# A first stage in halves: layer-norm factors by half of the tokens, the scores' chain before the last sum, a row load in the next stage

**Profiler page.** One profiled execution on the slowest core, in us unless ns is written; L12 is line 12 of the kernel. 1 busy time (PEld: TensorE's weight loads), 2 busy tenths in 40 slices (PEclk: granted clock), 3 DMA queues, 4 the chain that ended last, 5 costly groups with the idle time before them and its releaser, 6 DMA issues.

```text
span 709.9 us, 17212 instructions
## 1 busy us (share of the span) xinstructions
PE 615.6 (87%) x5932; PEld 528.0 (74%) x5932; DVE 569.5 (80%) x1421; ACT 465.6 (66%) x734; POOL 298.4 (42%) x415
## 2 busy tenths in 40 slices
PE   3527899999999999695999999989999989999980
PEld 3415788888888888594788888868787877788870
DVE  4759988988988987788988878796978887757494
ACT  2949887787887883358866674737776546665540
POOL 3312244353543410220031136475766617777771
PEclk9958999999999999997999999999999999999996
DMA  9984789989989910000050041020100115442345
GB/s 164 82 86 40 72 69 88 81 80 90 81 80 97 78 17 0 0 1 17 1 76 17 1 124 43 23 84 27 35 21 12 57 43 144 125 130 65 119 168 162
DMA packets 48946, 47.87 MB, mean 67 GB/s; under 512 B 7493, under 2 KB 42133, under 8 KB 48885
## 3 DMA queue, kind: packets, MB, share of 16 engines
q0 software_dynamic: 22464, 25.08, 31.5%
q1 hardware_dynamic: 25270, 20.44, 11.5%
q10 hardware_dynamic: 1152, 1.57, 0.8%
HBM read 84.74 MB, written 12.66 MB: 137 GB/s over the span
## 4 chain that ended last, share of the span: by engine, by line
PE 45%; issue 3%; ACT 2%; DVE 1%; POOL 1%; DMA 1%; POOLq 0%; DVEq 0%; ACTq 0%
PE PS L1292 30%; PE PS L1731 5%; PE PS L1705 5%; PE PS L1699 1%; PE PS L1674 1%; POOL ys L1647 1%; PE PS L1725 1%; PE PS L1319 1%; ACT work L253 1%; DVE X L1887 1%; DMA V<-ys 1%; PE PS L489 0%; ACT work L1337 0%; DMA ys<-work,mask 0%; PE PS L503 0%
## 5 line engine op out<-in xcount | busy, mean ns | idle before, releaser
L1292 PE MATMUL PS<-V,work 128*128 128x258 f16 x4048 | 456.1, 274 | 35.7 <-DVE work L1183 18.1
L1292 PEld LDWEIGHTS PS<-V,work 128*128 128x128 fp8e4 x4048 | 392.4, 98 | 97.6 <-issue 44.0
L253 ACT ACTIVATE work<-s_row,s_big 128x512 uint8<-128x512 f32 (+1 forms) x268 | 211.7, 862 | 77.1 <-DVE work L1178 70.7
L1178 DVE TENSOR_TENSOR work<-mask,work 128x512 uint32<-128x512 uint32 x128 | 95.0, 742 | 59.3 <-PE PS L1292 46.2
L245 DVE TENSOR_SCALAR work<-s_row,neg_s 128x512 uint8<-128x512 f32 (+1 forms) x244 | 140.3, 577 | 1.5 <-ACT s_row L905 1.5
L210 POOL DMA_DIRECT2D raw<-in_adj x128 | 70.6, 556 | 124.1 <-DVE turned L219 105.6
L1200 DVE TENSOR_TENSOR work<-mask,work 128x512 uint32<-128x512 uint32 x126 | 93.8, 744 | 0.1
L579 POOL DMA_INDIRECT xs<-mask x56 | 62.5, 1115 | 33.3 <-DVE mask L571 16.7
L1337 ACT ACTIVATE work<-PS,AC 128x258 f32<-128x258 f32 x128 | 51.9, 475 | 36.1 <-PE PS L1292 32.2
L1487 POOL TENSOR_TENSOR work<-work 128x258 f32<-128x258 f32 x56 | 44.5, 804 | 71.6 <-ACT work L1337 68.2
L228 ACT ACTIVATE mask<-turned 128x2048 uint16 (+2 forms) x36 | 61.6, 1714 | 10.6 <-DVE turned L219 10.6
(11 more groups left out here) (213 smaller groups left out, 575.9 us busy)
## 6 DMA issues: line engine op xcount, KB each, us to landing
raw<-in_adj POOLq DMA_DIRECT2D x128, 128.0 KB, 6.3
mask<-xs SPq DMA_DIRECT2D x70, 64.5 KB, 1.9
s_row<-s_rows SPq DMA_DIRECT2D x14, 256.0 KB, 3.2
V<-ys SPq DMA_DIRECT2D x7, 512.0 KB, 4.7
X<-in_x SPq DMA_DIRECT2D x8, 256.0 KB, 4.9
mask<-in_L_ffn_W SPq DMA_DIRECT2D x2, 1024.0 KB
out_x<-X ACTq DMA_DIRECT2D x24, 64.0 KB
xs<-raw SPq DMA_DIRECT2D x2, 516.0 KB
```

The costliest lines, as they stand in the source:

```text
L253: last = nc.scalar.activation(gate8[j % 2][:, :, s], s1_row[:, w % 2, :], ACT.Relu, scale=BIG, bias=s2_big[:, SUB * j + s:SUB * j + s + 1])
L1178: nc.vector.tensor_tensor(m1, adj_w, gate8[j % 2].rearrange("p i s -> p (i s)").bitcast(U32), ALU.bitwise_and).then_inc(m1_ready, 1)
L1292: last = nc.tensor.matmul(acc(ib, m), lhs[:, s, ib * P:ib * P + P], V[m][:, SUB * j + s, :], start=(j == 0 and s == 0), stop=(j == PANELS ...
```

**Timings so far.**

| what | us |
|---|---|
| profiled execution, its own time | 711.62 |
| its span in the trace | 709.9 |
| node stage 0: first operation to VectorE's last | 0.4 to 46.6 |
| attention 0: its first operation on VectorE | 51.2 |
| node stage 1: its first to VectorE's last | 294.0 to 327.0 |
| busy in 16 to 35 us (19 us): VectorE, ScalarE, TensorE | 15.06, 16.13, 10.67 |
| DMA engines busy in 0 to 16, 16 to 35, 35 to 56 us | 97%, 92%, 74% |

**Computes.**

```python
def _layernorm(x, axis=-1, eps=1e-05):
    m = jnp.mean(x, axis=axis, keepdims=True)
    v = jnp.var(x, axis=axis, keepdims=True)
    return (x - m) / jnp.sqrt(v + eps)
...
    def _L0_gnn_ref(node, adj, W, a):
        h = node @ W
        s1 = h @ a[:Fdim, 0]
        s2 = h @ a[Fdim:, 0]
        e = jax.nn.leaky_relu(s1[:, None] + s2[None, :], negative_slope=0.01)
        e = jnp.where(adj > 0, e, jnp.float32(NEG_INF))
        att = jax.nn.softmax(e, axis=1)
        return h + att @ node
...
    x = x + _L0_gnn_ref(_layernorm(x, axis=-1), adj, L0_gnn_W, L0_gnn_a)
    x = x + _L0_ffn_ref(_layernorm(x, axis=-1)[None], L0_ffn_weight, L0_ffn_bias)[0]
    x = x + _L1_gnn_ref(_layernorm(x, axis=-1), adj, L1_gnn_W, L1_gnn_a)
    x = x + _L1_ffn_ref(_layernorm(x, axis=-1)[None], L1_ffn_Wg, ...)[0]
```

**Change tried.** In node stage 0 the factors are worked out for each half of the tokens by itself: the second half's statistics stand between the first and the second part of the first half's factors, and `add(1)` between those of the second half's. The order of `turn`, `add` and `settle` follows (turn first, settle after odd panels), and the Sqrt table is loaded at the start. The last `add` stands behind the scores' chain, next to the first gates. In both node stages TensorE multiplies for the largest s2 before it turns s1, the Exp table is loaded at another place, and ScalarE copies the turned s1 after the exponentials; SyncE no longer waits for the store of s1 in the stage, but loads row 1 at the start of the attention, into the place from which s1 was stored. The rest of `norm_stats` gets the slice `t` in the same way as the lines shown.

```diff
@@ -258,7 +259,7 @@
-        def norm_stats(dve, tag, tmp, root_ready, var_ready):
+        def norm_stats(dve, tag, tmp, root_ready, var_ready, t=slice(0, TILES), between=None):
...
@@ -270,21 +271,23 @@
-            nc.vector.tensor_tensor(mean[:], stats[:, :, 1], stats[:, :, 4], ALU.add)
...
-            nc.vector.tensor_scalar(tmp[:, 0, :], tmp[:, 0, :], 1.0 / F, EPS, ALU.mult, ALU.add).then_inc(var_ready, 1)
+            nc.vector.tensor_tensor(mean[:, t], stats[:, t, 1], stats[:, t, 4], ALU.add)
...
+            nc.vector.tensor_scalar(tmp[:, 0, t], tmp[:, 0, t], 1.0 / F, EPS, ALU.mult, ALU.add).then_inc(var_ready, 1)
+            if between:
+                between()
             dve.wait_ge(root_ready, 1)
-            link(nc.vector.reciprocal(rstd[:], tmp[:, 2, :]))
+            link(nc.vector.reciprocal(rstd[:, t], tmp[:, 2, t]))
...
@@ -651,7 +654,8 @@
             x_T = [take([PW]) for _ in range(2)]
             tmp = [take([4, TILES]) for _ in range(1 + layer)]
             warg = take([3, TILES])
-            s1_T = take([P])
+            s1_T = s1_row[:, 1, 0:P]
             neg_mr = take([TILES])
             spare = take([2])
             W_in = take([2, F])
...
@@ -747,10 +751,6 @@
                 sp.wait_ge(s1T_in, 1)
                 sp.dma_start(s1_rows[layer], s1_T[0:TILES, :]).then_inc(rows_out, 16)
-                sp.wait_ge(rows_out, 16)
-                sp.wait_ge(rows_loaded[layer], 16)
-                sp.dma_start(s1_row[:, 1, :], row(layer, 1)).then_inc(rows_loaded[layer], 16)
             @block.gpsimd
             def _(pool):
@@ -825,14 +825,13 @@
                         last = nc.tensor.matmul(products(q)[:, s, 0:rhs.shape[1]], x_T[q % 2][:, s * P:s * P + P],
                                                 rhs, start=True, stop=True)
                     last.then_inc(prod_done, 1)
-                pe.wait_ge(s12_scaled, 1)
-                nc.tensor.transpose(PS[0:TILES, 6, 0:P], S12[:, 0, :], ident[:]).then_inc(s1T_done, 1)
                 pe.wait_ge(pmax, 1)
                 nc.tensor.matmul(PS[:, 0, 0:P], smax[:, 0:1].to_broadcast((P, P)), ident[:], start=True, stop=True)\
-                    .then_inc(s1T_done, 1)
+                    .then_inc(max_done, 1)
+                pe.wait_ge(s12_scaled, 1)
+                nc.tensor.transpose(PS[0:TILES, 6, 0:P], S12[:, 0, :], ident[:])
                 for s in range(SUB):
                     last = nc.tensor.matmul(PS[:, 7, s * P:s * P + P], S12[:, 0, s:s + 1].to_broadcast((P, P)),
                                             ident[:], start=True, stop=True)
@@ -849,21 +848,24 @@
             def root(act, k):
                 act.wait_ge(var_ready[k], 1)
-                nc.scalar.activation(tmp[k][:, 2, :], tmp[k][:, 0, :], ACT.Sqrt).then_inc(root_ready[k], 1)
-                if k == layer:
-                    nc.scalar.activation(spare[:, 1:2], ident[:, 0:1], ACT.Exp)
-            def normalise_half(act, c):
-                for s in (2, 3):
-                    t = SUB * c + s
+                buf, t = (tmp[k], slice(0, TILES)) if layer else (tmp[0], halves[k])
+                nc.scalar.activation(buf[:, 2, t], buf[:, 0, t], ACT.Sqrt).then_inc(root_ready[k], 1)
+            def exp_table():
+                nc.scalar.activation(spare[:, 1:2], ident[:, 0:1], ACT.Exp)
+            def normalise_last(act, c):
+                act.wait_ge(mr_ready, 1 + c // SUB)
+                for t in range(SUB * c + 2, SUB * c + SUB):
                     last = nc.scalar.activation(val[:, t, :], X[:, t, :], ACT.Identity, scale=rstd[:, t:t + 1],
                                                 bias=neg_mr[:, t:t + 1])
                 last.then_inc(val_in_act, 1)
             @block.scalar
             def _(act):
+                if layer == 0:
+                    act.wait_ge(ident_ready, 2)
+                nc.scalar.activation(spare[:, 0:1], ident[:, 0:1], ACT.Sqrt)
                 if layer == 0:
                     act.wait_ge(weights_T, 1)
                     nc.scalar.copy(W_T[:, 0:2, :].rearrange("p k f -> p (k f)"), PS[:, 6, 0:2 * P])\
@@ -873,9 +875,7 @@
                     nc.scalar.copy(Wf_back, PS[:, 7, 2 * P:3 * P])
                     nc.scalar.copy(W_back[:, :, F:F + 2], PS[:, 6, 0:4].rearrange("p (k f) -> p k f", k=2))\
                         .then_inc(prepared, 1)
-                if layer == 1:
-                    nc.scalar.activation(spare[:, 0:1], ident[:, 0:1], ACT.Sqrt)
+                    root(act, 0)
                 for q, (k, c) in enumerate(chunks):
                     if layer == 1 and q == 1:
                         root(act, 0)
@@ -888,25 +888,28 @@
                         root(act, 1)
                     if q and chunks[q - 1][0] == layer:
                         outs(act, q - 1)
-                    if layer == 0 and c == 1:
-                        root(act, 0)
-                        act.wait_ge(mr_ready, 1)
-                        normalise_half(act, 0)
-                    if layer == 0 and c:
-                        normalise_half(act, c)
-                    if layer == 0 and c in (2, 4, 6):
-                        settle(act, 0, c // 2 - 1)
+                    if layer == 0:
+                        if c == 1:
+                            normalise_last(act, 0)
+                        if c:
+                            normalise_last(act, c)
+                        if c in (1, 3, 5):
+                            settle(act, 0, c // 2)
+                        if c == 2:
+                            root(act, 1)
+                            exp_table()
                 outs(act, len(chunks) - 1)
                 if layer == 0:
                     settle(act, 0, 3)
-                act.wait_ge(s1T_done, 1)
-                nc.scalar.copy(s1_T[0:TILES, :], PS[0:TILES, 6, 0:P]).then_inc(s1T_in, 1)
+                else:
+                    exp_table()
                 act.wait_ge(row0_done, 1)
                 nc.scalar.copy(s1_row[:, 0, :], PS[:, 7, :]).then_inc(rows_loaded[layer], 16)
                 act.wait_ge(args_ready, 1)
                 nc.scalar.activation(BD[:, 0, :], warg[:, 2, :], ACT.Exp).then_inc(exps_ready, 1)
                 nc.scalar.activation(BD[:, 1, :], warg[:, 2, :], ACT.Exp, scale=alpha).then_inc(exps_ready, 1)
                 nc.scalar.activation(AC[:], warg[:, 0:2, :], ACT.Exp).then_inc(exps_ready, 1)
+                nc.scalar.copy(s1_T[0:TILES, :], PS[0:TILES, 6, 0:P]).then_inc(s1T_in, 1)
                 act.wait_ge(neg_ready, 1)
                 act.wait_ge(rows_loaded[layer], 16)
@@ -917,6 +920,10 @@
                 def add(c):
                     q = step[0, c]
+                    if layer == 0:
+                        for t in (SUB * c, SUB * c + 1):
+                            last = normalise(val[:, t, :], t)
+                        last.then_inc(val_in, 1)
                     dve.wait_ge(prod_done, q + 1)
                     if layer == 1:
                         dve.wait_ge(bias_in, c + 1)
@@ -938,7 +945,7 @@
                 if layer == 0:
                     dve.wait_ge(x_loaded[0], 16 * GROUPS)
-                    statistics(range(TILES // 2))
+                    statistics(range(TILES // 2)).then_inc(stats_read, 1)
                     dve.wait_ge(loaded, 16 * 5)
                     dve.wait_ge(weights_in, 1)
                     nc.vector.tensor_reduce(W_sum[:, 0, :], W_T, AX.X, ALU.add).then_inc(summed_w, 1)
@@ -948,26 +955,33 @@
                     dve.wait_ge(summed_w, 2)
                     nc.vector.tensor_tensor(W_c, W_T, W_sum[:, 1, :].rearrange("p (k o) -> p k o", o=1)
                                             .to_broadcast((P, 3, F)), ALU.subtract).then_inc(centred, 1)
-                    dve.wait_ge(x_loaded[1], 16 * GROUPS)
-                    last = statistics(range(TILES // 2, TILES))
+                    def second_half():
+                        dve.wait_ge(x_loaded[1], 16 * GROUPS)
+                        statistics(range(TILES // 2, TILES)).then_inc(stats_read, 1)
+                    def factors_of(h, between):
+                        t = halves[h]
+                        dve.wait_ge(stats_read, h + 1)
+                        norm_stats(dve, f"{L}{h}", tmp[0], root_ready[h], var_ready[h], t, between)
+                        nc.vector.scalar_tensor_tensor(neg_mr[:, t], mean[:, t], -1.0, rstd[:, t], ALU.mult, ALU.mult)\
+                            .then_inc(mr_ready, 1)
+                    factors_of(0, second_half)
+                    turn(dve, 0, 0)
+                    add(0)
+                    factors_of(1, lambda: add(1))
+                    for c in range(2, PANELS - 1):
+                        if c % 2 == 0:
+                            turn(dve, 0, c // 2)
+                        add(c)
                 else:
                     last = statistics(LAST_PANEL)
-                last.then_inc(stats_read, 1)
-                dve.wait_ge(stats_read, 1)
```

(56 more changed lines are left out.)

**Effect.** The kernel now needs 0.65% less time.

The changed kernel takes 707.34 us (median of 5 runs, 706.85 to 707.82) against 711.62 us before (here 5 runs too, 711.01 to 712.81): 4.28 us less, a ratio of 0.9935 with a 95% interval of 0.9923 to 0.9948. The profiled execution took 707.82 us, its span is 706.1 us (709.9 us before).

What follows compares the result with a forecast made beforehand. The prediction took the end of the first stage, where no single engine is full, to gate the time. Savings of 3.9 to 6.8 us there plus 0.63 us made 4.5 to 7.4 us: 706.4 us, range 703.8 to 709.3 us.

Steps and rivals of the forecast that it cites:

- A microsecond off the end of the stage is a microsecond off the time: First stage: no engine is full and its end gates the attention, so time saved at that end is saved in total.
- The two waits ahead of the panels: First stage, VectorE: waits of 1.16 us for x's second half and 1.51 us for the root; loop starts some 3 us sooner.
- a second set of factor operations: First stage, inside the loop: thirteen added operations of about 0.2 us each, costing 2.5 us.
- SyncE's wait for its store and its load of row 1 lie on the path: End of first stage: SyncE issued row 1 at 47.56 us, after VectorE's 46.61 us; removing this saves up to 6.8 us.
- 3.26 us behind that load: End of first stage: the time from SyncE's issue of row 1 to the attention's first operation, which might stay or go.
- 3.9 us forecast if the gap stays: End of first stage: the saving if 3.26 us still pass before the attention; up to 6.8 us if they go.
- Moving the last sum takes 1.7 us off the path: First stage, VectorE: the last sum with its two normalisations, 1.7 us, leaves the path to the scores.
- In the second node stage 0.63 us go: Second node stage: the Exp table load moves behind the scores' last copies, removing VectorE's wait of 0.63 us.
- The loads of the adjacency: First stage: if they set the last transposes and the attention's start, and mask settling delays score copies, about 711 us.
- 4.5 to 7.4 us together: Whole kernel: the summed saving from the end of the first stage and the second node stage, forecast as 706.4 us.

**Why the prediction was right, and where its mechanism was not.**

**The main cause.** The attention starts when GpSimd's drain at the barrier ends, 50.8 us before and 46.9 us after, and that drain ends when the last of GpSimd's adjacency loads have landed: in all eight traces it ended 0.7 to 1.1 us after the last landing, and the attention's first operation came 0.4 us after the last drain of any engine. The change brings the loads forward, because a buffer is loaded again once VectorE has transposed it: the last transpose comes at 35.48 us instead of 38.54 us, its loads are issued at 37.01 instead of 40.08 us and have landed by 45.9 instead of 49.8 us, and the attention's first operation comes at 47.35 instead of 51.18 us. These 3.83 us are nearly all of the gain. With the two last loads taken out of the stage, the first operation came at 44.50 us, 0.40 us behind VectorE's end; with all of the change but the halves (the factors worked out for each half of the tokens, and the order that follows), it stayed at 51.46 us and the kernel took 711.71 us, no gain; with the halves alone, it came at 47.49 us, and the time was 708.05 us against 712.02 us beside it. The landing of row 1, at 50.8 us in the kernel before, is not what the attention waited for: with the halves alone row 1 landed at 48.7 us, 1.2 us behind the first operation.

How the halves bring the landing forward is read from rows; no run moves one transpose alone. Before, the first transpose came at 22.61 us, the buffers were not loaded again in time, and the DMA engines ran partly dry: a share of 0.57 in 20 to 25 us, against 1.08 to 1.13 around it. After, the first transpose comes at 18.14 us and the share is 1.12. By these two rows some 2.5 us of full work were lost (an estimate: half of five microseconds), of the 3.9 us by which the last landing moved. The three traces without the halves have this gap (0.57, 0.60 and, with the transposes put ahead of the sums, 0.70), the five with them do not (1.12 or 1.13). The last transpose by itself decides less: in the four traces with the halves and all loads, the last loads were issued between 35.99 and 37.01 us, and those issued last landed first, at 45.9 us.

**Point by point.**

- *A microsecond off the end of the stage is a microsecond off the time.* Right for the attention behind it, which lasted 242.88 us before and after.
- *The two waits ahead of the panels go, a second set of factor operations comes, and the scores are scaled at about 38.2 us instead of 41.52 us.* Right: 38.45 us. But the scores' chain did not set the end: with only the transposes put ahead of the sums, the scores were scaled at 42.41 us, 0.89 us later than before, and the attention still started 1.02 us earlier.
- *SyncE's wait for its store and its load of row 1 lie on the path, and 3.26 us behind that load come of themselves.* This is the step that failed in the mechanism. The 3.26 us were not a cost behind SyncE's issue: they were what was left of GpSimd's drain, which ended at 50.8 us while SyncE's ended at 48.1 us. That the sum came out near the truth (3.9 us forecast if the gap stays, 3.83 us measured) is chance: the gap behind the end of the other engines was 3.26 us before and 3.24 us after, though VectorE's end moved by 2.5 us, SyncE's by 4.6 us, and neither sets the barrier. With SyncE's load put back alone, SyncE ended at 47.95 us, 4.65 us later, and the attention started 1.46 us later; GpSimd's drain was last there too, at 48.4 us.
- *Moving the last sum takes 1.7 us off the path.* It took it off VectorE's path, which is not the one. With the sum put back alone the kernel took 708.13 us (interval of the ratio to before 0.9926 to 0.9959, against 0.9923 to 0.9948 with it moved): not told apart.
- *In the second node stage 0.63 us go, with VectorE's wait for ScalarE's copy.* Right: the stage is 0.59 us shorter, 32.70 against 33.29 us. From the statistics of its second panel to the scaling of the scores it took 20.42 us in every trace with the Exp table load moved, and 21.15 or 21.16 us in every trace without. The gain needs the later row load too: with the load put back alone the stage lasted 33.30 us, as its end, from that scaling to the attention, took 5.55 us instead of 4.74 us.
- *The loads of the adjacency, which keep the DMA engines above 90% busy, might set the start of the attention and give nearly all back.* This was named as the way to no change. Its mechanism was the right one, its sign was wrong: the loads do set the start, but they come forward. The 92% in 16 to 35 us on which this rests is a mean, and it hid the gap in which these engines had little to do.
- *4.5 to 7.4 us together, 706.4 us.* Measured 4.28 us and 707.34 us, a little below the sum. In the profiled pair 0.96 us went in the second attention: 128 matmuls behind a pause of 2.2 us took 15.92 us at a granted clock that fell to 0.50 (1.2 GHz), where before they ran at 1.00 (2.4 GHz) behind the same pause and took 14.96 us. This fall stands in the four traces in which row 1 is loaded in the attention, and in none of the four in which it is loaded in the stage; what ties the two together the runs do not show. Each trace is one execution, and the mean granted clock of one execution lay between 0.954 and 0.967 in 35 executions of the kernel before, whose profiled one had 0.967; so the fall may belong to the executions and not to the change.

**What stays open.** From the issue of the last loads to the end of the drain it took 9.9 us in the changed kernel, and 10.7 to 11.6 us in the six other traces that keep these loads, with the DMA engines at shares of 1.06 to 1.12 between 36 and 44 us in all seven. With the row load or the last sum put back alone, the loads were issued 0.2 and 0.65 us earlier and the attention still started 1.46 and 0.77 us later. Whether these two parts help the landing, or whether it varies by itself, was not settled. Nor was a run made that closes the gap in the DMA engines' work and leaves the rest as it was.

**What to carry to other kernels.**

A barrier waits for the queue whose drain ends last, and here an otherwise idle GpSimd was the last of all, since its drain ended only when its loads had landed: before the end of a stage is priced, each engine's own drain at the barrier is to be read. When the end of every computing engine lies some microseconds ahead of the next stage's first operation, the gap has an owner; looking for it comes before adding it to the sum as a constant. What lets the loads start (here a transpose that frees the buffer) then belongs on the path, the first as much as the last: the DMA engines' share is to be read in short stretches, since a mean of 92% hid five microseconds at 57%.

**What the runs showed of the hardware.**

GpSimd's drain at a barrier took 1.21 us with no load in flight and 7.8 to 10.3 us with loads of 128 KB, which it had issued itself, on their way; it ended 0.7 to 1.1 us after the last of them had landed. SyncE's drain did not wait in this way: in the kernel before it ended at 48.1 us, right behind the issue of a load of 256 KB that landed at 50.8 us. In the changed kernel the four last issues took 2.14 us of GpSimd's time, 37.01 to 39.15 us, and the loads landed 4.8 to 7.3 us behind their issue, by 45.9 us at the latest; the drain ended at 46.9 us. The Trainium skill says of loads that GpSimd issues (page "Perfetto Trace Analysis", section "DMA Instruction — SWDGE (GPSIMD)") that the profile's end is when the descriptors are written, not when the data has been moved. The trace agrees: the four issues end at 39.15 us, and the loads land up to 6.8 us later.
